# A graph kernel's start reordered: counting interleaved with loads, and row passes without index copies

## The edit

SyncE loads the shape constants first, then the destinations, sources and edge types, and the other weights afterwards. Loads of 127 partitions are cut into one of 112, one of 15 and, as before, one of the last partition. ScalarE now issues the loads of the edge features, through two buffers. VectorE begins the count when the destinations have come; after each fourteenth of the count's steps it takes the dot products of one feature chunk, and after the first of them also the work on sources and weights. The temporary of the integer ids lies in a buffer of its own and no longer in the fill buffer, so VectorE does not wait for the fill writes. In the five row passes GpSimd no longer copies 16 columns of indices into a small buffer ahead of each 16 gathers: each gather names its column of `idx`, and the loops over tiles are written out, 416 groups of 4 gathers for each pass.

```diff
--- before.py
+++ after.py
@@ -121,7 +121,6 @@
         fill_s = acc_view(8 * C + T + FILL * RD, FILL * RS)
         regroup = acc_view(0, T // NRB * RD)
         assert T // NRB * RD <= 5 * C
-        tcol_i = fill_d[:, 0:C].bitcast(I32)
 
         at = [8 * C + T]
 
@@ -156,10 +155,11 @@
         pos = small[:, 0:8]
         pos_i = [small[:, 8 * k:8 * k + 8].bitcast(I32) for k in (1, 2, 3)]
         row_i = [small[:, 8 * k:8 * k + 8].bitcast(I32) for k in (4, 5)]
-        chunk8 = cnt
+        chunks8 = [cnt, base]
         rel_raw = ws(EC * P)
         rel_left = ws(EC * P)
         iota_f = ws(EC * P)
+        ids_i = ws(C, I32)
         assert at[0] <= WORK
 
         at[0] = 0
@@ -172,7 +172,6 @@
         sq = ws(W // 2 * HID)
         tile_sums = ws(2 * T)
         assert at[0] <= WORK
-        idx_w = [small[:, SLOTS * k:SLOTS * k + SLOTS].bitcast(I32) for k in (0, 1)]
         idx_r = [small[:, 8 * k:8 * k + 8].bitcast(I32) for k in (0, 1)]
         ssq = [small[:, 16 + 4 * k:20 + 4 * k] for k in range(2)]
         rs_x, rs_t, rs_p = small[:, 24:28], small[:, 28:32], small[:, 40:44]
@@ -207,8 +206,11 @@
 
 
         weights_in = sem("weights_in")
+        shapes_in = sem("shapes_in")
+        dst_in = sem("dst_in")
         edges_in = sem("edges_in")
-        ea8_in = sem("ea8_in")
+        ids_clear = sem("ids_clear")
+        ea8_in = [sem(f"ea8_in{k}") for k in range(2)]
         fill_ready = sem("fill_ready")
         fills_done = sem("fills_done")
         dve_step = sem("dve_step")
@@ -388,7 +390,14 @@
             def row(name):
                 return A[name].rearrange("(a f) -> a f", a=1)
 
-            loads = [(consts[:, :], A["shape_consts"]), (w1a[:, :], A["L0_gnn_W1"][0:D, :]),
+            sp.dma_start(consts[:, :], A["shape_consts"]).then_inc(shapes_in, 16)
+            sp.wait_ge(ids_clear, 1)
+            for v, name, done in ((dst_i, "dst", dst_in), (src_i, "src", edges_in), (ety_i, "edge_type_460", edges_in)):
+                for a, b in PARTS:
+                    sp.dma_start(v[a:b, :], A[name][a * C:b * C].rearrange("(p c) -> p c", c=C)).then_inc(done, 16)
+                sp.dma_start(v[P - 1:P, 0:LAST], A[name][(P - 1) * C:E].rearrange("(a c) -> a c", a=1)).then_inc(done, 16)
+
+            loads = [(w1a[:, :], A["L0_gnn_W1"][0:D, :]),
                      (b2col[:, :], A["L0_gnn_b2"].rearrange("(f a) -> f a", a=1)),
                      (attn[:, :], A["L2_gnn_w_attn"].rearrange("k a -> a k").to_broadcast([P, W])),
                      (w2[:, :, :], A["L0_gnn_W2"].rearrange("(a p) f -> p a f", a=2)),
@@ -415,30 +424,12 @@
             for k in range(2):
                 r0 = (k + 1) * RD - ED
                 sp.dma_start(w1b_two[k][r0:r0 + ED, :], A["L0_gnn_W1"][D:D + ED, :]).then_inc(weights_in, 16)
-            for v, name in ((src_i, "src"), (dst_i, "dst"), (ety_i, "edge_type_460")):
-                sp.dma_start(v[0:P - 1, :], A[name][0:(P - 1) * C].rearrange("(p c) -> p c", c=C)).then_inc(edges_in, 16)
-                sp.dma_start(v[P - 1:P, 0:LAST], A[name][(P - 1) * C:E].rearrange("(a c) -> a c", a=1)).then_inc(edges_in, 16)
-
             sp.wait_ge(fill_ready, 2)
             fd = rec_d.rearrange("(p r) w -> p (r w)", p=P)
             fs = rec_s.rearrange("(p r) w -> p (r w)", p=P)
             for k in range(8):
                 sp.dma_start(fd[:, k * FILL * RD:(k + 1) * FILL * RD], fill_d).then_inc(fills_done, 16)
                 sp.dma_start(fs[:, k * FILL * RS:(k + 1) * FILL * RS], fill_s).then_inc(fills_done, 16)
-
-            for q in range(NE8):
-                if q:
-                    sp.wait_ge(tanh_dot, q)
-                n = CE8
-                c0 = q * n
-                sp.dma_start(chunk8[0:P - 1, 0:n * W], A["edge_attr_8"][0:(P - 1) * C, :].rearrange("(p c) k -> p (c k)", c=C)[:, c0 * W:(c0 + n) * W]).then_inc(ea8_in, 16)
-                m = max(0, min(LAST - c0, n))
-                if m:
-                    a0 = (P - 1) * C + c0
-                    sp.dma_start(chunk8[P - 1:P, 0:m * W], A["edge_attr_8"][a0:a0 + m, :].rearrange("(a c) k -> a (c k)", a=1)).then_inc(ea8_in, 16)
-                else:
-                    sp.dma_start(chunk8[P - 1:P, 0:W], A["edge_attr_8"][0:1, :]).then_inc(ea8_in, 16)
-
 
             ea = A["edge_attr_32"]
             top, mid = 112, P - 1
@@ -637,30 +628,17 @@
                         for c in range(4 * h, 4 * h + 4):
                             gather(tab_p, ring3, c, k, c)
 
-            def copied(n):
-
-                return TT + 1 + (n - 2) * TURNS
-
             def row_gathers(n):
 
-                def turn4(jj):
-                    for k in range(2):
-                        j = 2 * jj + k
-                        for h in range(4):
-
-                            wait(pool, sums_in_psum, groups(n) + 4 * j + h - 3)
-                            if h == 0:
-                                pool.wait_ge(idx_copied, copied(n) + j + 1)
-                            if h == 3 and not (isinstance(j, int) and j == TURNS - 1):
-                                pool.tensor_copy(idx_w[1 - k], idx[:, bass.ds((j + 1) * SLOTS, SLOTS)]).then_inc(idx_copied, 1)
-                            admitted()
-                            for c in range(4 * h, 4 * h + 4):
-                                pool.indirect_dma_start(
-                                    out=ring_128[:, c, :], out_offset=None, in_=TABLES[n][:, :],
-                                    in_offset=bass.IndirectOffsetOnAxis(ap=idx_w[k][:, c:c + 1], axis=0)).then_inc(gathered[c], 16)
-                pool.wait_ge(idx_copied, copied(n))
-                pool.tensor_copy(idx_w[0], idx[:, 0:SLOTS]).then_inc(idx_copied, 1)
-                loop(pool, TURNS // 2, turn4, peel_first=True, peel_last=True)
+                for u in range(2 * TT):
+
+                    wait(pool, sums_in_psum, groups(n) + u - 3)
+                    admitted()
+                    for t in range(4 * u, 4 * u + 4):
+                        slot = t % SLOTS
+                        pool.indirect_dma_start(
+                            out=ring_128[:, slot, :], out_offset=None, in_=TABLES[n][:, :],
+                            in_offset=bass.IndirectOffsetOnAxis(ap=idx[:, t:t + 1], axis=0)).then_inc(gathered[slot], 16)
 
             pool.wait_ge(columns_ready, NRB)
             pool.wait_ge(carried, 4 * CT)
@@ -680,6 +658,18 @@
         @block.scalar
         def _(act):
 
+            act.wait_ge(fill_ready, 1)
+            for q in range(NE8):
+                wait(act, tanh_dot, q - 1)
+                k, c0 = q % 2, q * CE8
+                for a, b in PARTS:
+                    act.dma_start(chunks8[k][a:b, 0:CE8 * W], A["edge_attr_8"][a * C:b * C, :].rearrange("(p c) k -> p (c k)", c=C)[:, c0 * W:(c0 + CE8) * W]).then_inc(ea8_in[k], 16)
+                m = max(0, min(LAST - c0, CE8))
+                if m:
+                    a0 = (P - 1) * C + c0
+                    act.dma_start(chunks8[k][P - 1:P, 0:m * W], A["edge_attr_8"][a0:a0 + m, :].rearrange("(a c) k -> a (c k)", a=1)).then_inc(ea8_in[k], 16)
+                else:
+                    act.dma_start(chunks8[k][P - 1:P, 0:W], A["edge_attr_8"][0:1, :]).then_inc(ea8_in[k], 16)
             act.wait_ge(tanh_dot, NE8)
             nc.scalar.activation(tanh_c, tanh_c, ACT.Tanh).then_inc(tanh_ready, 1)
 
@@ -1129,11 +1119,12 @@
             link, straight = ch.link, ch.straight
 
 
+            v.memset(dst_i, TRASH * P)
             v.memset(src_i, TRASH * P)
-            v.memset(dst_i, TRASH * P)
-            v.memset(ety_i, 0)
+            v.memset(ety_i, 0).then_inc(ids_clear, 1)
             v.memset(rel_raw, 0.0)
-            v.memset(chunk8, 0.0)
+            v.memset(chunks8[0], 0.0)
+            v.memset(chunks8[1], 0.0)
             v.memset(w1b_two[0][:, :], 0.0)
             v.memset(w1b_two[1][:, :], 0.0)
             v.memset(ones_b[:, :], 1.0)
@@ -1144,38 +1135,42 @@
             straight(v.memset(fill_s, 0.0))
             v.memset(fill_d.rearrange("p (r w) -> p r w", w=RD)[:, :, 1], -1.0)
             v.memset(fill_s.rearrange("p (r w) -> p r w", w=RS)[:, :, 1], -1.0).then_inc(fill_ready, 1)
-            dve.wait_ge(weights_in, 16 * NLOADS)
+            dve.wait_ge(shapes_in, 16)
             v.tensor_copy(cbf[:, 0:4 * P], consts[:, :])
-            v.tensor_copy(iota_h[:, :], iota_f)
-            parts = rel3[:, :].rearrange("p (e s n) -> p e s n", e=EC, s=3)
-            whole, left = (x.rearrange("p (e n) -> p e n", e=EC) for x in (rel_raw, rel_left))
-            straight(v.tensor_copy(parts[:, :, 0, :], whole))
-            straight(v.tensor_tensor(left, whole, parts[:, :, 0, :], ALU.subtract))
-            straight(v.tensor_copy(parts[:, :, 1, :], left))
-            straight(v.tensor_tensor(left, left, parts[:, :, 1, :], ALU.subtract))
-            straight(v.tensor_copy(parts[:, :, 2, :], left))
             straight(v.tensor_scalar(rest_b, lower, -1.0, 1.0, ALU.mult, ALU.add))
 
```

(62 more changed lines are left out.)

## The computation

```python
edge_index = stack([src, dst])
x = x + L0(h, edge_index, edge_attr_32, ...)  # MLP of h[src] and 32 edge features, segment sum by dst
x = x + L1(h, rel_emb, w_neighbor, w_loop, src, dst, edge_type_460)  # 2 rounds of h[src] + rel_emb[type], mean by dst
x = x + L2(h, edge_attr_8, w_attn, W_lin, src, dst):
    sum_tanh = segment_sum(tanh(edge_attr_8 @ w_attn), dst)
    beta = softmax(sum_tanh / N, axis=1)
    return (beta * segment_sum(h[src], dst)) @ W_lin.T
x = x + L3(h, edge_index, W1, b1, W2, b2, W3, b3)  # 2 rounds of h[dst] averaged by src
```

## The kernel as it stood

| | before |
|---|---|
| median of 3 runs | 20037.32 us (20035.61 to 20060.58) |
| the profiled execution, its own time | 20042.11 us |
| its span in the trace | 20040.3 us |
| VectorE busy | 11310.1 us (56%) |
| GpSimd busy | 12744.2 us (64%) |
| TensorE matmul busy | 10685.4 us (53%) |
| ScalarE busy | 2536.6 us (13%) |
| row gathers of the five row passes (L658), busy | 4751.9 + 1583.5 + 1584.1 us, x8320 |
| scatters of the records (L607), busy | 1504.8 + 1513.6 us, x3136 |

### Its profile

The page is one execution under the profiler, slowest core; times in us unless marked ns, Lnnn a source line. Parts: engine busy times, 40 slices in busy tenths (PEclk is TensorE's granted clock), DMA queues, the critical chain, the costliest instruction groups (busy, mean ns, idle before and its releaser), DMA issues. The chain is left out here.

```text
span 20040.3 us, 272227 instructions
## 1 busy us (share of the span) xinstructions
PE 10685.4 (53%) x54522; PEld 8127.4 (41%) x54522; DVE 11310.1 (56%) x42179; ACT 2536.6 (13%) x6425; POOL 12744.2 (64%) x13853
## 2 busy tenths in 40 slices
PE   0633332222799999178886444334444677754444
PEld 0100000000688888145555333333333666653333
DVE  1866665555788888777775444454444444444444
ACT  0000000000344444034443000000000000000000
POOL 0277776666566565067775777737775577767776
PEclk9855555555899999599998555555555555555555
DMA  2011110000233333112223222232223222232223
GB/s 90 9 27 27 27 25 23 23 23 23 73 88 88 88 88 79 33 47 50 50 50 59 52 52 52 51 82 52 52 52 58 59 52 52 52 54 52 52 52 68
DMA packets 911640, 1046.10 MB, mean 52 GB/s; under 512 B 450386, under 2 KB 719578, under 8 KB 908756
## 3 DMA queue, kind: packets, MB, share of 16 engines
q0 software_dynamic: 446464, 794.71, 17.5%
q1 hardware_dynamic: 465108, 250.66, 4.5%
HBM read 909.96 MB, written 134.51 MB: 52 GB/s over the span
## 5 line engine op out<-in xcount | busy, mean ns | idle before, releaser
L905 PE MATMUL pair<-work 128*128 128x128 f32 x16640 | 3887.8, 408 | 4515.8 <-DMA work<-h_rows,small 2000.2
L1373 DVE TENSOR_TENSOR acc<-acc,pair 128x128 f32 (+1 forms) x9984 | 3297.9, 330 | 4910.4 <-PE pair L905 3638.2
L658 POOL DMA_INDIRECT work<-h_rows,small x4992 | 4751.9, 952 | 1600.0 <-issue 1304.3
L905 PEld LDWEIGHTS pair<-work 128*128 128x128 f32 x16640 | 3367.6, 300 | 4891.0 <-issue 3801.0
L607 POOL DMA_INDIRECT rec_d<-work,small x1568 | 1504.8, 960 | 1338.1 <-issue 1317.3
L1362 DVE TENSOR_SCALAR work<-consts,loc 128x128 f32<-128x128 f32 x8320 | 1885.0, 308 | 822.0 <-DVE acc L1373 820.4
L621 POOL DMA_INDIRECT work<-tab_p,small x1664 | 1648.2, 991 | 940.7 <-issue 488.9
L607 POOL DMA_INDIRECT rec_s<-work,small x1568 | 1513.6, 965 | 743.5 <-issue 499.8
L658 POOL DMA_INDIRECT work<-l3b_rows,small x1664 | 1584.1, 952 | 499.9 <-issue 416.8
L658 POOL DMA_INDIRECT work<-l3a_rows,small x1664 | 1583.5, 952 | 500.7 <-issue 416.9
L840 PE MATMUL pair<-work,ones_b 128*128 128x512 bf16 x784 | 476.2, 607 | 1758.3 <-DVE work L1182 1735.6
(11 more groups left out here) (222 smaller groups left out, 15044.6 us busy)
## 6 DMA issues: line engine op xcount, KB each, us to landing
work<-h_rows,small POOLq DMA_INDIRECT x4992, 2.5
rec_d<-acc SPq DMA_DIRECT2D x8, 3762.0 KB, 31.5
acc<-rec_d SPq DMA_DIRECT2D x13, 2304.0 KB
work<-rec_d SPq DMA_DIRECT2D x208, 144.0 KB, 2.2
work<-tab_p,small POOLq DMA_INDIRECT x1664
work<-l3a_rows,small POOLq DMA_INDIRECT x1664, 2.5
work<-l3b_rows,small POOLq DMA_INDIRECT x1664, 2.5
rec_d<-work,small POOLq DMA_INDIRECT x1568
```

Source lines behind the costliest of these rows:

```text
L658: pool.indirect_dma_start(out=ring_128[:, c, :], out_offset=None, in_=TABLES[n][:, :], in_offset=bass.IndirectOffsetOnAxis(ap=idx_w[k][:, ...
L905: last = mm(pair[h][:, at + c * P:at + (c + 1) * P], ring_128[:, slot + c, :], cols(sel_p[s], c), start=True, stop=True)
L1373: return v.tensor_tensor(dst, dst, srcv, ALU.add)
```

## Forecast, written ahead of the run

The prediction took the kernel's start as bound by loads and the row passes by GpSimd's gathers. From 20037 us it took 409 for the count's earlier end and 60 for the row passes: 19568 us, range 19500 to 19650.

## Timing with the edit

Run time went down by 2.6%.

The changed kernel takes 19525.49 us (median of 4, 19523.95 to 19542.87) against 20036.47 us (20035.5 to 20060.58) for the kernel before on the same chip: a ratio of 0.9744 with a 95% interval of 0.9727 to 0.9761, and 511.0 us less. The two traced executions are 499.2 us apart (20040.3 and 19541.1 us).

The account below looks back on a forecast made before the run.

Parts of the forecast that it names:

- its two terms: The two gains subtracted from 20037 us: 409 us from an earlier end of the count and 60 us from the row passes.
- The start: VectorE's count would end at about 406 us instead of 815, and the kernel's end gains the same 409 us.
- the row passes: Four passes of 104 turns bound by GpSimd's gathers would give at most 83 us without index copies; 60 us taken.
- The start of the count: VectorE would begin the count at about 24 us, after some 19 us of memsets and 4 us of id arithmetic.
- The allowance for waiting: In VectorE's count, 20 us allowed for waiting on loads, moving its end from about 386 to about 406 us.
- 14 loops instead of one: Splitting VectorE's count into 14 loops may add 10 us to it.
- the third and fourth chunk: Feature chunk loads that may sit behind the 32 MB of fill writes during the count; 20 us of waiting allowed.
- the loss per turn of 16 gathers: In GpSimd's row passes, a turn with an index copy loses at most 0.20 us: 20.16 us against 19.96.
- The pass with relation types: The row pass that has TensorE waits in it; no gain was counted for it.
- The feared rival: Written-out gathers lose 0.1 us each in instruction supply or issue, taking back 830 us: about 20460 us; slower given chance 0.04.

## Review

### Why the prediction was right, and which of its terms were off

The kernel went from 20036.47 to 19525.49 us, forecast were 19568 us in a range of 19500 to 19650. The direction, the two sources and roughly their proportion were right; the forecast gain of 469 us was 42 us short of the 511 us that came, and its two terms were off in opposite ways. The start gave 442.2 us instead of 409 (33 more) and the row passes 53.0 instead of 60 (7 less), in the traces; 4.0 us more were gained between the count and the first row gather, and 11.8 us is how much further apart the medians are than the traced executions.

- **The main cause** is that VectorE no longer idles before the count, and everything after the count moves forward by as much. The count's result was copied at 815.85 us and now is at 373.63 us: 442.2 us of the gain. 274.6 us of that idle time had been waits for the 14 chunks of edge features, 10.05 us for the first and over 20 us for each of the others (the prediction had over 20 us for all 14), and 159.1 us the wait for the fill writes that pad the record tables. The first gather of the five row passes, 7.8 ms later, still comes 446.2 us earlier, so nothing was given back in between.
- **What took the waits away is two things, each enough for most of it.** With only the 127-row loads cut at 112, in the old order, the count ended at 512.2 us and the kernel took 19709.7 us; with only the new order and whole loads it ended at 512.1 us and the kernel took 19642.9 us, the better row passes included; the kernel before took 20015.6 us on that chip. The cut makes a chunk's wait 4 us instead of 20, and frees SyncE to start the fill writes 61 us earlier (23.8 us instead of 84.6). The order hides most loads of either speed behind the count: with whole loads 138.4 us of waiting for them was left at its beginning, with cut ones nothing. Which part of the new order does it (the interleaving, the second chunk buffer, the separate buffer that takes the wait for the fill writes away) was not tried. The prediction counted the new order and the cut as one and did not say what each was worth.
- **The start of the count** was forecast at about 24 us from the memsets and id arithmetic, and was 23.4.
- **The allowance for waiting, 20 us, and for 14 loops instead of one, 10 us,** were the mis-sized terms, and they make 30 of the 32 us by which the count ended earlier than the forecast 406 us. Waiting for chunks measured nothing: in the changed kernel VectorE's only wait in the count is the one-hots' for TensorE, 36.8 us in total against 35.6 before. From 23.4 to 373.6 are 350.2 us; less 309 of counting, 4.0 of id arithmetic, 7.3 of weight centring and 14 times 2.2 of dot products, nothing is left for loops. The prediction expected the third and fourth chunk to sit behind the fill writes. The fill writes do run beside the count, with DMA at 0.80 busy and 328 GB/s from 40 to 140 us, but these chunks are asked for nearly two fourteenths of the count ahead (the third is issued at 58.8 us and used at 104.3), and 45 us was enough.
- **The row passes** were forecast at 60 us, from 15 us in each of four passes; they gave 53.0 us in the traces, and 48.5 us when put alone into the kernel before. The reason, index copies between gathers, was right: with the loops written out but the copies kept, the last pass took 2100.9 us, as with loops (2101.3), on one chip. The mis-sized step is the loss per turn of 16 gathers: at most 0.20 us was read from one turn, and 0.14 taken, while the last pass gave 10.2 us over 104 turns (2103.4 to 2093.2 us), or 0.10 each. Part of the difference is not the change's. The median duration of a gather was 947 ns in the trace of the changed kernel and 944 before, but with the same row passes and whole loads it was 944 too, and with the old passes and the loads cut 946. With those whole loads and no copies the last pass took 2086.9 us, and on the same chip with the new start and the copies, at 945 ns, 2101.3 us: 14.4 us. So a pass that GpSimd binds gives 10 to 14 us, and what sets those 3 ns is open. The pass with relation types, for which nothing was counted, gave little: 2204.0 to 2201.5 us.
- **The feared rival,** that 8320 written-out gathers would be starved of instructions at 0.1 us each, did not come. (Its time was forecast at 20460 us, which is the forecast without any gain of the row passes plus 832 us.) The instruction queue moved 1.02 MB in 124 packets instead of 0.39 MB in 47, and the gap ahead of a gather stayed at 0.30 us.

Why an uncut load is slow is seen in the trace of the kernel before. While nothing but 127-row loads ran (of ids in the first line, of a feature chunk in the second), the 16 DMA engines were busy a 0.06 share (core 0, us, busy us of each engine, clock, DMA share, GB/s):

```profile
40.00:80.00 40.00, 0.00 (x0) 0.00 (x0) 0.00 (x0) 0.00 (x0) 0.00 (x0) 1.00 0.06 26
216.00:230.00 14.00, 0.00 (x0) 0.00 (x0) 0.00 (x0) 0.00 (x0) 0.00 (x0) 1.00 0.06 25
```

0.06 of 16 engines is one engine, and 25 to 26 GB/s is what it moves; the fill writes got 409 GB/s at a share of 1.00 (26 to 110 us of the kernel with the cut alone). A chunk's 444.5 KB at 25 GB/s are 18 us, most of the 20 us wait. The Trainium skill, "DMA: Bandwidth & Descriptors", in the section on why a DMA increments its semaphore by 16 and not by 1, says that a load uses the largest number of engines up to 16 that divides its outer dimension, so that 127 partitions go to one engine; the trace agrees, with its share of 0.06. By that rule 112 rows use all 16 and the 15 that remain use 15, and the wait of 4 us with the loads cut is in line with it.

What stays open: why executions of one kernel differ. The 11.8 us by which the medians (511.0) are further apart than the traced executions (499.2) come from that: the traced execution of the changed kernel was the slowest of its four, 17.4 us above their median, and that of the kernel before 5.6 us above its own. Executions of one kernel on one chip differ by up to 25 us here (20035.5 to 20060.58), and the kernel before takes 20015.6 to 20060.9 us by chip, so terms under some 10 us can't be assigned.

### What to carry to other kernels

Before a long stage, look for an engine that idles on loads while the DMA share stands at one sixteenth: cut a load of 127 rows into 112 and 15, which took a chunk's wait from 20 to 4 us here, or give it something to hide behind. Ask of each fix what it is worth alone, as here two fixes of 304 us each were worth 442 us together. In a loop that GpSimd's indirect DMAs bind, even a 0.2 us copy between them costs about 0.1 us, since the engine's steps beside it stretch, and 520 of them were worth about 50 us.

### What the runs showed that was not expected

- The steps beside an index copy were 1.32, 1.28 and 1.32 us instead of 1.25: 0.17 us for one copy of 0.20 us, of which the first step carries only 0.07. That is one copy; steps of 1.29 and 1.33 us stand without one too. Over a whole pass, on that chip, it took 2100.9 us with the copies and 2086.9 without them (with whole loads at the start), 0.13 us for each of the 104 copies, with gathers of 946 and 944 ns; between the kernels before and after it was 0.10 us.
- In the kernel before, GpSimd's first instruction of the second of the five row passes took 6.78 us: an index copy. In the changed kernel, which has no such copy, the first gather of that pass took 6.88 us instead, so that delay is not the copy's. What it is wasn't tried.
- Instruction fetch for 8320 gathers that stand written out, 2.6 times the bytes of before, cost GpSimd nothing that can be told from these executions: 19558.4 us against 19557.7 us with loops, the index copies kept in both.
